# Expert slots one by one instead of in pairs, in a kernel of attention and a product-key expert layer

### What does this kernel compute?

```python
x = x + attn(layernorm(x))     # 16 heads, window 256, relative bias
xn = rmsnorm(layernorm(x))
q = xn @ w_q.T                 # 8 heads, two halves of 128
s1, i1 = top_k(q1 . keys1, 8); s2, i2 = top_k(q2 . keys2, 8)
fs, pk = top_k(all 64 sums s1 + s2, 8); fi = i1 * 256 + i2 at pk
hidden = gelu(xn . expert_down[fi]) * relu(fs)      # 64 experts for each token
x = x + sum over the 64 of hidden * expert_up[fi]
```

### Which lines change?

A group is one slot instead of two. ScalarE takes gelu after every slot's sum. On VectorE, weighting and diagonal of the slot before stand at the head of the step, ahead of the step's own product, instead of behind it. Four diagonals are held in a ring, as one slot each; before there were two pairs. The residual addition moves from step 2 to step 1. TensorE takes one slot's two matmuls in every step.

```diff
-GS = 2
+GS = 1
+ND = 4
@@ scalar: unchanged text, with GS = 1 the gelu follows every slot
                 elif k % GS == GS - 1:
@@ tensor
-                if k % GS != 1 or q < 0 or t == NQT:
+                if q < 0 or t == NQT or (q == NQT - 1 and g >= 62):
                     continue
                 w.wait_ge(*diag_ok.at((q, g)))
@@ vector
             if what == "slot":
+                q, g = (t, k // GS - 1) if k >= GS else (t - 1, 64 // GS - 1)
+                if q >= 0 and t < NQT and not (q == NQT - 1 and g >= 62):
+                    w.wait_ge(*gelu_ok.at((q, g)))
+                    done(e.tensor_tensor(out=hw[:, GS * g:GS * (g + 1)],
+                                         in0=act[:, GS * g:GS * (g + 1)],
+                                         in1=wall[:, 64 * (q % 2) + GS * g:
+                                                  64 * (q % 2) + GS * (g + 1)], op=AO.mult))
+                    if g >= ND:
+                        w.wait_ge(*up_ok.at((q, g - ND)))
+                    elif q > 0:
+                        w.wait_ge(*up_ok.at((q - 1, 64 + g - ND)))
+                    e.tensor_scalar(out=diag[:, 128 * (g % ND):128 * (g % ND + 1)],
+                                    in0=ident[:, :], scalar1=hw[:, g:g + 1], scalar2=None,
+                                    op0=AO.mult).then_inc(*diag_ok.up((q, g)))
                 if t < NQT:
                     b = (64 * t + k) % NG
...
-                q, g = (t, k // GS - 1) if k >= GS else (t - 1, 64 // GS - 1)
-                if k % GS == 0 and q >= 0 and t < NQT:
-                    w.wait_ge(*gelu_ok.at((q, g)))
-                    done(e.tensor_tensor(out=hw[:, GS * g:GS * (g + 1)],
...
-                    e.tensor_tensor(
-                        out=diag[:, 128 * GS * p:128 * GS * (p + 1)].rearrange(
-                            "p (s j) -> p s j", j=128),
-                        in0=ident[:, :].unsqueeze(1).to_broadcast([128, GS, 128]),
-                        in1=hw[:, GS * g:GS * (g + 1)].unsqueeze(2).to_broadcast([128, GS, 128]),
-                        op=AO.mult).then_inc(*diag_ok.up((q, g)))
-                if k == 2 and 0 < t < NQT:
+                if k == 1 and 0 < t < NQT:
```

More of the change, by code:

```diff
@@ L114, in build_core_program @@
     prob3, probt3 = gb[:, 6144:12288], gb[:, 12288:18432]
-    diag = sb("diag", [128, 2 * GS * 128], BF16)
+    diag = sb("diag", [128, ND * 128], BF16)
     bns = sb("bns", [128, 12], F32)
@@ L344, in tensor @@
                         e.matmul(psU[:, 512 * half:512 * (half + 1)],
-                                 diag[:, 128 * (s % (2 * GS)):128 * (s % (2 * GS) + 1)],
+                                 diag[:, 128 * (s % ND):128 * (s % ND + 1)],
                                  gb[:, 2048 * b + 1024 + 512 * half:
@@ L716, in weigh_last @@
                                  op=AO.mult))
-            w.wait_ge(*up_ok.at((NQT - 1, 64 - 2 * GS - 1)))
-            e.tensor_scalar(out=diag[:, 128 * (s % (2 * GS)):128 * (s % (2 * GS) + 1)],
+            w.wait_ge(*up_ok.at((NQT - 1, s - ND)))
+            e.tensor_scalar(out=diag[:, 128 * (s % ND):128 * (s % ND + 1)],
                             in0=ident[:, :], scalar1=hw[:, s:s + 1], scalar2=None,
```

### What does the profiler show before the change?

The page is one execution under the profiler, slowest core; times in us unless marked ns, Lnnn a source line. Parts: engine busy times, 40 slices in busy tenths (PEclk is TensorE's granted clock), DMA queues, the critical chain, the costliest instruction groups (busy, mean ns, idle before and its releaser), DMA issues.

```text
span 3368.7 us, 42025 instructions; the slowest of 8 cores (3357.3 to 3368.7 us)
## 1 busy us (share of the span) xinstructions
PE 1694.9 (50%) x12016; PEld 926.4 (28%) x12016; DVE 1682.5 (50%) x4458; ACT 2042.9 (61%) x3752; POOL 1044.4 (31%) x1053
## 2 busy tenths in 40 slices
PE   6545555545455454555455555454554445554333
PEld 4323222322233222322232223222332223222100
DVE  3546364463634546355463644636345463554633
ACT  3384765847567484664847658475674856658443
POOL 1233232332323333232232333323333333333331
PEclk9776766767677675776767667676776767776555
DMA  9999999999999999999999999999999999999998
GB/s 167 170 167 172 171 168 172 169 172 169 169 173 169 172 169 169 175 169 173 169 172 172 168 173 168 172 169 170 173 168 175 167 169 174 170 171 166 172 169 149
DMA packets 157478, 571.98 MB, mean 170 GB/s; under 512 B 17984, under 2 KB 18368, under 8 KB 156096
## 3 DMA queue, kind: packets, MB, share of 16 engines
q0 software_dynamic: 151056, 550.57, 100.7%
q1 hardware_dynamic: 6192, 18.73, 1.7%
HBM read 1111.34 MB, written 8.39 MB: 332 GB/s over the span
## 4 chain that ended last, share of the span: by engine, by line
DMA 41%; ACT 16%; DVE 15%; issue 15%; PE 11%; DVEq 1%; another core or an unknown queue 1%; POOL 0%; ACTq 0%; POOLq 0%
DMA gb<-expd,fi 41%; ACT gb L610 6%; DVE gb L742 4%; ACT att L672 3%; ACT L672 3%; PE psU L360 2%; DVE idx L883 2%; ACT att L600 2%; DVE val L879 2%; PE psA L564 2%; PE psB L321 1%; DVE diag L765 1%; PE psT L509 1%; PE psA L497 1%; DVE hw L756 1%
## 5 line engine op out<-in xcount | busy, mean ns | idle before, releaser
L962 POOL DMA_INDIRECT gb<-expd,fi x1024 | 1030.6, 1006 | 2289.4 <-PE psU L360 2045.9
L610 ACT ACTIVATE gb<-gb 128x1024 bf16<-128x1024 bf16 x1023 | 1077.6, 1054 | 1013.1 <-DVE gb L742 999.1
L360 PE MATMUL psU<-gb,diag 128*128 128x512 bf16 x2044 | 766.9, 515 | 757.3 <-DVE diag L765 709.4
L742 DVE TENSOR_TENSOR gb<-gb,xn 128x1024 bf16<-128x1024 bf16 x1023 | 700.2, 690 | 856.7 <-DMA gb<-expd,fi 787.1
L360 PEld LDWEIGHTS psU<-gb,diag 128*128 128x128 bf16 x2044 | 217.5, 119 | 1134.3 <-issue 1075.8
L509 PE MATMUL psT<-ident,att 128*128 128x128 bf16 x720 | 81.8, 271 | 477.5 <-ACT att L600 384.6
L765 DVE TENSOR_TENSOR diag<-ident,hw 128x256 bf16<-128x256 bf16 x511 | 217.4, 425 | 89.3 <-DVE hw L756 81.6
L756 DVE TENSOR_TENSOR hw<-act,wall 128x2 f32<-128x2 f32 x511 | 80.0, 157 | 276.2 <-ACT act L621 272.2
L621 ACT ACT_TABLE_LOAD x150 | 192.4, 1283 | 19.6 <-ACT gb L610 0.8
L509 PEld LDWEIGHTS psT<-ident,att 128*128 128x128 bf16 x720 | 57.6, 119 | 519.1 <-issue 519.1
L610 ACT ACTIVATION_READ_ACCUMULATOR gb<-gb 128x1 f32 x1023 | 193.1, 189 | 0.0
(11 more groups left out here) (159 smaller groups left out, 2432.6 us busy)
## 6 DMA issues: line engine op xcount, KB each, us to landing
gb<-expd,fi POOLq DMA_INDIRECT x1024
xr<-xh SPq DMA_DIRECT2D x18, 512.0 KB
out<-xr SPq DMA_DIRECT2D x15, 512.0 KB
wp<-wpd POOLq DMA_DIRECT2D x4, 1024.0 KB, 77.2
wk<-wkd POOLq DMA_DIRECT2D x8, 256.0 KB, 26.3
wv<-wvd POOLq DMA_DIRECT2D x2, 1024.0 KB, 42.5
wo<-wod POOLq DMA_DIRECT2D x2, 1024.0 KB, 55.2
wq<-wqd POOLq DMA_DIRECT2D x4, 256.0 KB, 8.2
```

The costliest lines, as they stand in the source:

```text
L360: m = e.matmul(psU[:, 512 * half:512 * (half + 1)], diag[:, 128 * (s % (2 * GS)):128 * (s % (2 * GS) + 1)], gb[:, 2048 * b + 1024 + 512 * ...
L610: e.activation(out=gd, in_=gd, func=AF.Copy, accum_out=hid[:, k:k + 1]).then_inc(*hid_ok.up((t, k)))
L742: e.tensor_tensor(out=gd, in0=gd, in1=xn[:, D * (t % 2):D * (t % 2 + 1)], op=AO.mult).then_inc(*dot_ok.up((t, k)))
L962: e.indirect_dma_start(out=gb[:, 2048 * b:2048 * (b + 1)], out_offset=None, in_=expd[:, :], in_offset=IndirectOffsetOnAxis(ap=fi[:, 64 * ( ...
```

### How long did it take before?

| what | before |
|---|---|
| time, median of 3 | 3394.25 us |
| profiled execution, its time and span | 3370.21 us, 3368.7 us |
| busy share PE, DVE, ACT, POOL | 50%, 50%, 61%, 31% |
| gathers, first and last start | 1,024, from 99.0 to 3334.2 us |
| mean granted TensorE clock | 0.69 |
| one exponential of 128x384, and the read of its sum | 0.576 us, 0.19 us (two of them for each table load) |

### What did the forecast say?

Gathers bound the kernel before at 202 us a tile; a closed loop would take over at 216 (184 bare, plus 12.8, 9, 4 and 6), 14 us more in each of 15 tiles, 210 us: 3600 us, range 3470 to 3720.

### Did it help?

New time over old: 1.0719, so slower.

The kernel after took 3636.24 us (median of 6 runs, 3633.23 to 3640.07), the one before 3392.66 us (6 runs, 3388.37 to 3398.53) beside it: a ratio of 1.0719, interval 1.0709 to 1.073, 243.6 us slower.

What follows compares the result with a forecast made beforehand.

Steps and rivals of the forecast that it cites:

- the gathers bound the kernel before: Whole kernel before: gathers start 3.16 us apart, 202 us for a tile of 64 slots, and set the end.
- an earlier release of buffers is worth nothing: Gather buffers: the change frees one earlier, which gains nothing while the gather queues are full.
- The bare loop: From one product through sum, gelu, weight and diagonal to the next: 2.88 us, 184 us for 64 slots.
- The gelu table loads and the exponentials in the loop: Per tile on ScalarE: ten gelu table loads add 12.8 us, eight exponentials with their loads add 9 us.
- gelu and exponential keep changing ScalarE's table: On ScalarE: ten gelu table loads a tile at 1.28 us each, and a load with each of eight exponentials.
- The inverse roots: Two inverse roots a tile, with their loads and waits, add an estimated 4 us to the loop.
- The search for the top keys: Where VectorE's work exceeds ScalarE's 1.7 us half of the loop: an estimated 6 us a tile.
- The sum: Whole kernel after: 3600 us, from 216 us a tile against 202 in 15 tiles, 210 us more.
- only 15 tiles pay and the last one stays with the gathers: The 15 tiles carrying the next tile's work lose 14 us each; the last has only the 2.88 us loop.
- The way to the other side: Extra work falls in existing waits, loop stays under 202 us a tile, ring absorbs peaks: about 3390 us; within 0.2%: 0.07.
- the additional instructions cost nothing of their own: Some 0.2 us of ScalarE and 0.15 of VectorE for every second slot, already counted in the loop.

### Why was the prediction right?

The main cause, shown: with weighting and diagonal ahead of the product, one slot at a time, each product waits until the slot before has gone through product, sum, gelu, weight and diagonal. That loop, with the table loads and the attention work that pass through it, takes 221.4 us for a tile of 64 slots, and the gathers it replaces as the bound took 204.1. ScalarE and VectorE, 60% and 49% busy, wait for each other, and no product waits for a gather any more (787.1 us before). With the same instructions and only that block moved back behind the product, the kernel took 3422.63 us, 1.0025 of the kernel before as measured beside it, where the change as made is at 1.0719 of the kernel before in a series of its own.

Point by point:

- That the gathers bound the kernel before, in the attention too, and that an earlier release of buffers is worth nothing: held. The DMA share of before was 1.02 to 1.03 in all four stretches of a tile. The pace was taken as 202 us a tile, from the gathers' first and last start; the middle tiles took 204.1. Counted to the last landing, on which the last product starts at 3361.47 us, the 1,024 gathers come to 203.9 us for 64.
- The bare loop, foreseen at 2.88 us: measured 2.88 us in the last tile (2.83 in plain slots of the first).
- The gelu table loads and the exponentials in the loop, foreseen for the eight attention loads as 8 x 1.28 + 9 = 19 us over the bare loop: held. The eight slots that have both take 5.2 us each, together 18.6 us over it, with 2.57 of the 5.21 us of one slot in its two table loads. With gelu replaced by a copy, slots 20 to 35 took 51.0 us instead of 68.7.
- What the attention puts into the loop beside them, for which there was no term: missed. Slots 20 to 35 measured 68.7 - 46.1 = 22.6 us over the bare loop, and 3.8 of these lie in slots 23, 27 and 31, where VectorE's row maximum stands ahead of the weighting and waits for TensorE's scores (2.08 us in one of them, where the weighting started 1.4 us after its gelu had ended).
- That gelu and exponential keep changing ScalarE's table: held. The Trainium skill ("ScalarE: Activation LUTs", Table sets: the hidden batching unit) lists gelu and exp in different sets; the trace agrees, as replacing the gelu alone took the 151 + 120 table loads at the gelu and attention lines, and the 30 at the inverse roots, to none: the trace has one in all, from the start.
- The inverse roots, foreseen at 4 us and two loads (2.6): slots 0, 1, 42 and 43 measured 17.1 - 11.5 = 5.6 us over the bare loop, with the residual addition among it, for which there was no term.
- The search for the top keys, foreseen at 6: measured 48.5 - 40.3 = 8.2 us. This and the missing attention term are why a tile came to 221.4 us instead of 216.
- The sum, 3600 us against 3636.24: its nearness is partly luck. Over 15 tiles the loop was put 81 us too short and the gathers 32 us too short, which leaves 49; the ends of the kernel, told next, also didn't go as foreseen.
- That only 15 tiles pay and the last one stays with the gathers: missed in both halves. The last tile (to its last slot but one) was faster than before, 180.1 us against 190.2: it ran at 2.90 us a slot, close to the bare loop and under the gathers' 3.2, and no product waited, so the buffers held enough landed rows when it began. The first tile lost 30.5 us (226.0 against 195.5), not 14: before, it began 16.1 us after the first gather did and took 8.6 us less than a middle tile, and after, it took 4.6 us more than one, with the rest of its own key search in its first six slots. Over the profiled spans: first product 8.0 us later, first tile 30.5, fourteen tiles 240.9, last tile -10.1, and -1.2 from there to the end, together the 268.0 us between them but for rounding. The profiled execution of before was some 24 us below its median of 3392.66, so the medians differ by less, 243.6 us; why it was faster isn't known.
- The way to the other side, that the additional work falls where the other engine waits anyway and the ring of buffers absorbs the peaks: it did not happen, and the reason is the floor, the shortest time in which a slot can pass. With the diagonal behind the product the attention slots were nearly as slow (65 us against 69) and the ring did absorb it, since eight slots then passed in 21 us with products 1.10 us apart. In the loop no slot passed in less than 2.8 us, against 3.2 us of the gathers: the 30 plain slots took 87.1 us where gathers at 3.19 us take 95.7, so they win back 8.6 us, and attention, search and roots lose 25.8 by the same measure (134.3 against 108.5).
- That the additional instructions cost nothing of their own: nearly. One slot at a time with the old order is 0.25% (0.16 to 0.35%) above the kernel before. What makes up this quarter of a per cent isn't settled; the DMA share is 1.03 in all four stretches of the tile that was looked at.
- It takes both parts of the change, single slots and the place ahead of the product. Pairs with their diagonals ahead of the product were at 1.0006 (0.9989 to 1.0024): two slots then share one turn of the loop, foreseen at 3.8 us and measured at 4.1, where the gathers take 6.4. And it takes the table loads: with the order as changed but gelu replaced by a copy, which also takes 382 us of work off ScalarE, the kernel was at 1.0048 (1.0031 to 1.0065).

### What carries over to other kernels?

Where engines run in strict order, look for the wait placed ahead of an engine's own next independent piece of work: it closes a loop over all engines that the item passes, and its length is the sum of their latencies, whatever their busy shares. Compare that length, with everything that is interleaved into it (table loads above all), with the pace of the bound resource for the same items, and ask for more than a bare fit: a stage that falls behind is won back only at the difference. One item of distance, either a group of two or the wait put behind the next product, was enough here to bring the 7% down to 0.25% or less.

### What did the runs show of the hardware?

The latencies between engines are steady: five steps from the trace before, one of them (gelu to weight) only put at about 0.30 us, gave 2.88 us, and the loop ran at 2.88 in the last tile and at 2.83 in plain slots of the first. The runs of the kernel bound by its loop lay as close together as those of the one bound by gathers (3633.23 to 3640.07, 3388.37 to 3398.53), but its profiled span agreed with its median to 0.5 us (3636.7, 3636.24), while the kernel before had a profiled span of 3368.7, a median of 3392.66, and a median of 3413.4 in another series of runs. The kernel after ran in one series only, so whether the loop is as steady from series to series no run shows.

In the profiled execution of after, TensorE's mean granted clock was 0.64 on one die and 0.66 on the other, with the engine's matmuls the same in number, against 0.69 before; in its five other runs it was 0.65 to 0.66 on both, at the same times to 0.2%. With the block moved back it was 0.64 to 0.68, and the kernel lost only 0.25%.
